# Four graph layers on one core: the last layer's node pass rebuilt, GpSimd taken out of the first two node passes

## The chip, the core and the metric

The kernel runs on one core of a Trainium2 chip, as one program. The metric is the time of the whole program on the device, in microseconds (us); less is better. TensorE does matmuls and transposes into PSUM, VectorE (DVE) and ScalarE (ACT) do element-wise work, GpSimd (POOL) does element-wise work and issues indirect DMAs, SyncE (SP) issues plain DMAs.

## What is computed

```python
h = relu(layernorm(x));  x = x + L0(h)   # PNA: two-sided aggregation over 12500 edges
h = relu(layernorm(x));  x = x + L1(h)   # GCN: sum of scaled neighbours, plus h, @ W.T + b
h = relu(layernorm(x));  x = x + L2(h)   # edge softmax over 16 values, summed, then a linear layer
h = relu(layernorm(x));  x = x + L3(h)   # two GAT convolutions, with self loops
```

There are 50000 nodes with 64 values each (padded to 51200) and 12500 edges, all float32. In L3 every node without edges still has its self loop: the first convolution gives it `elu(h @ W1 + b1)` (W1 is 64x256), the second multiplies that by W2 (256x64), to which two columns of attention logits are added here (66 in all).

## The kernel before

The program alternates between edge passes (98 blocks of 512 edges, gathered and scattered by indirect DMAs that GpSimd issues) and node passes (50 chunks of 128 x 16 nodes, a tile of 128x1024 values, double-buffered by `u = c % 2`). Every stage ends in a barrier of all engines, so the times of the stages add up. The stages around the change, in order:

- **The first node pass** (`pna_out_pass`, tiles `o_`). SyncE loads x, h and the two aggregates of a chunk. GpSimd forms `rest = x + ga + gb + base_b` (L1152 to L1154) and, later, `yb = y + gcn_b` (L1161). TensorE transposes h and multiplies it (L1091, L1104); ScalarE copies the transposed tile out of PSUM (L1099). VectorE adds product and rest into y (L1219), subtracts the mean (L897 to L899), makes the variance (L903 to L906) and the normalised rows `o_h` (L913) and `o_hs` (L1228), and adds the second product and yb into z (L1236). ScalarE squares (L921) and takes the root (L925). `interleaved` runs the first part of chunk c beside the last part of chunk c-1.
- **The sum pass** (`sum_pass`, tiles `gcn_`): for each block GpSimd issues four gathers and four scatters, TensorE transposes, VectorE scans, TensorE multiplies, and VectorE scales the rows by one `tensor_tensor` of 128x256 (L1769) into a single buffer.
- **The second node pass** (`gcn_out_pass`, tiles `e_`). GpSimd forms `x2 = xin + din` (L2072) and `xb = x2 + node_b` (L2073); VectorE waits for both, normalises x2, and adds product and xb into z (L2125) and ends (L2126). GpSimd's first step for chunk c waits for `z_made` of chunk c-2, and so comes behind VectorE's last step of that chunk.
- **The last layer's node pass** (`sums_out_pass`, tiles `v_`). A chunk is four units w of 512 nodes: w // 2 = v picks a half of the transposed tile, w % 2 = q the even or odd node of each pair (a transposed 128x512 tile has the 64 values of even nodes in rows 0 to 63 and those of odd nodes in rows 64 to 127). The first product (L2309) multiplies all 128 rows by `conv1_pair[:, q]`, in which the 64 rows of the other node are zero, once for each half f of the 256 hidden values. ScalarE makes exp and relu of it (L2227, L2228), VectorE min and sum (`v_g`, L2231), TensorE the second product with 8 matmuls per unit (L2319), VectorE takes it from PSUM (L2420). The logits (8 matmuls, L1104) and four copies of x, h and logits into `hx` complete a chunk; `ob = tx + hx` (L2427) is the output. GpSimd adds `bias2` to x into `hx` (L2290); for chunk c it waits until the stores of chunk c-2 have landed, those of `tx` and `ob` (L2365) among them.

In that pass each engine's work is written out by hand in `step(a, b)`, where b is the chunk being convolved and a the one being normalised. TensorE's order is logits, units 0 and 1 of the first product, second product of unit 0, unit 2, second product 1, unit 3, transposes of the next chunk, second products 2 and 3. There is one PSUM bank and one low, high and g tile for each f, two banks for the second product. The order is held by counting semaphores: a first product waits for `parts_made` (ScalarE has read the bank), a second product for `g_made` and `tx_made`.

Of the kernel before, what the change touches and what calls it, by code (L numbers as in the profile page):

```python
# [19 lines left out]
P = 128  # L20
D = 64
TB = 4
# [496 lines left out]
def make_constants(nc, c):  # L519
    class K:  # L520
        pass

    def sb(n, shape, dt=F32):
        return c.enter_context(nc.sbuf_tensor(n, shape, dt))

    K.ident, K.ones, K.zeros = sb("ident", [P, P]), sb("ones", [P, 512]), sb("zeros", [P, ZW])
    K.upper, K.lower, K.ones16 = sb("upper", [P, P], F16), sb("lower", [P, P], F16), sb("ones16", [P, P], F16)
    K.bins = sb("bins", [P, 512], F16)
    setup_constants(nc, K)
    return K  # L530
# [26 lines left out]
def pna_weights(nc, S, K, side, share, inp, shared):  # L557

    n = side.name
    with Stage(nc) as c:  # L560
# [28 lines left out]
        with nc.Block() as block:  # L589
# [6 lines left out]
            def _(dve):  # L596
# [26 lines left out]
                if share == 1:  # L623
                    link(dve.memset(shared.base_w2[:, :], 0.0))
# [237 lines left out]
def by_node(row, n):  # L862

    return row.unsqueeze(1).to_broadcast([P, CJ, n])
# [243 lines left out]
def pna_out_pass(nc, S, K, x, h, agg_a, agg_b, W, base_out, scaled_out):  # L1108
# [4 lines left out]
    with Stage(nc) as c:  # L1113
# [6 lines left out]
        def sem(x):  # L1120
# [3 lines left out]
        rest, y, yb, h1, hs, z = (two(x, [P, CJ, D]) for x in ("rest", "y", "yb", "h1", "hs", "z"))  # L1124
# [4 lines left out]
        own, rest_made, rest_own, y_ready, y_made, yb_made, h1_made, hs_made, z_ready, z_made = (sem(x) for x in (  # L1129
            "own", "rest_made", "rest_own", "y_ready", "y_made", "yb_made", "h1_made", "hs_made", "z_ready", "z_made"))  # L1130

        with nc.Block() as block:
# [10 lines left out]

            @block.gpsimd
            def _(pool):
                chain = Chain(pool, rest_own)

                def first(c, u, m):
                    ready(pool, loaded[u], m, 64)
                    if not (isinstance(c, int) and c < 2):  # L1150
                        pool.wait_ge(y_made, c - 1)
                    chain.link(pool.tensor_tensor(rest[u][:, :, :], xin[u][:, :, :], ga[u][:, :, 0:D], ALU.add))  # L1152
                    chain.link(pool.tensor_tensor(rest[u][:, :, :], rest[u][:, :, :], gb[u][:, :, 0:D], ALU.add))
                    pool.tensor_tensor(rest[u][:, :, :], rest[u][:, :, :], by_node(W.base_b[:, :], D), ALU.add  # L1154
                                       ).then_inc(rest_made, 1)

                def second(c, u, m):
                    ready(pool, y_made, c)
                    if not (isinstance(c, int) and c < 2):
                        pool.wait_ge(z_made, c - 1)  # L1160
                    pool.tensor_tensor(yb[u][:, :, :], y[u][:, :, :], by_node(W.gcn_b[:, :], D), ALU.add  # L1161
                                       ).then_inc(yb_made, 1)

                skewed(pool, pairs, first, second, chain)
# [46 lines left out]
            def _(dve):  # L1211
                chain = Chain(dve, own)

                def first(c, u, m):
                    ready(dve, y_ready, c)
                    ready(dve, rest_made, c)
                    if not (isinstance(c, int) and c < 2):
                        dve.wait_ge(yb_made, c - 1)
                    dve.tensor_tensor(y[u][:, :, :], by_pairs(p_y[:, :, :]), rest[u][:, :, :], ALU.add).then_inc(y_made, 1)  # L1219
# [12 lines left out]
                def second(c, u, m):  # L1232
                    ready(dve, z_ready, c)
                    ready(dve, yb_made, c)
                    before(dve, stored_z[u], m, 16)
                    dve.tensor_tensor(z[u][:, :, :], by_pairs(p_z[:, :, :]), yb[u][:, :, :], ALU.add).then_inc(z_made, 1)  # L1236
# [457 lines left out]
def sum_pass(nc, S, K, n, table, width, index, field, end_field, flags, weight, target, scale=None):  # L1694

    with Stage(nc) as c:
# [15 lines left out]
        with nc.Block() as block:  # L1712
# [39 lines left out]
            def _(dve):  # L1752
# [3 lines left out]
                def body(g, u, m):  # L1756
# [268 lines left out]
def gcn_out_pass(nc, S, K, base, delta, W, base_out, ends_out):  # L2025
# [4 lines left out]
    with Stage(nc) as c:  # L2030
# [3 lines left out]
        def sem(x):  # L2034
# [9 lines left out]
        own, pool_own, x2_made, h_made, z_ready, z_made = (sem(x) for x in (  # L2044
            "own", "pool_own", "x2_made", "h_made", "z_ready", "z_made"))
# [8 lines left out]
        with nc.Block() as block:  # L2054
# [8 lines left out]

            @block.gpsimd
            def _(pool):
                chain = Chain(pool, pool_own)

                def first(c, u, m):
                    ready(pool, loaded[u], m, 32)
                    if not (isinstance(c, int) and c < 2):  # L2070
                        pool.wait_ge(z_made, c - 1)
                    chain.link(pool.tensor_tensor(x2[u][:, :, :], xin[u][:, :, :], din[u][:, :, :], ALU.add))  # L2072
                    pool.tensor_tensor(xb[u][:, :, :], x2[u][:, :, :], by_node(W.node_b[:, :], D), ALU.add  # L2073
                                       ).then_inc(x2_made, 1)
                skewed(pool, pairs, first, nothing, chain)
# [1431 lines left out]
```

## Time and profile before

| | us |
|---|---|
| median of 3 runs | 12390.21 |
| lowest and highest of them | 12377.45, 12392.68 |
| the profiled execution, its own time | 12382.69 |
| its span in the profile | 12381.1 |
| mean granted TensorE clock, share of 2.4 GHz | 0.709 |

| stage | from | to | us |
|---|---|---|---|
| first node pass | 4010 | 4858 | 848 |
| sum pass | 4858 | 5957 | 1099 |
| second node pass | 5957 | 6672 | 715 |
| message pass | 6672 | 8450 | 1778 |
| last layer's node pass | 8450 | 9744 | 1294 |

The stage borders are the starts of the first DMA or instruction of each stage. What a change in one stage is worth is read from the time of one chunk in that stage, 50 times.

### The profile page before, as it was taken

To read this page: it belongs to the slowest core of one execution; us is meant where nothing else is said; L and a number is where in the kernel's file an instruction comes from. 1 tells how busy PE (TensorE), PEld (TensorE's weight loads), DVE (VectorE), ACT (ScalarE), POOL (GpSimd) and SP (SyncE) were. 2 spreads that over 40 slices of the span, in tenths; PEclk is the share of its full clock that TensorE was granted. 3 is DMA by queue.
4 is the path that set the end of the run, shared out by engine and by line. 5 is a ranking of instruction groups with operands and counts; after the bars stand their busy time and mean duration, and the time that the engine had idled before them with its cause. 6 is when DMAs were issued, how large, how long until landed. Compare 5 with 4: busy or idle time off the path is not lost. (4 is left out here: it accounts for less than half of the span.)

```text
span 12381.1 us, 132020 instructions
## 1 busy us (share of the span) xinstructions
PE 7545.6 (61%) x34206; PEld 5613.2 (45%) x34206; DVE 7636.7 (62%) x18396; ACT 3152.1 (25%) x5874; POOL 7637.9 (62%) x6674
## 2 busy tenths in 40 slices
PE   3566666654554454333455555557888888887776
PEld 2445555543444443222343222224666566665665
DVE  6978888876665996111454333334666677776665
ACT  0122222223333221000111000004556433332211
POOL 0077777766776666777435777772000477776777
PEclk8677777776666776555566666667888899997555
DMA  5344432222222453111232222222222222222222
GB/s 193 109 121 120 124 95 75 73 65 63 63 64 67 182 191 133 31 33 34 106 130 83 33 33 34 34 33 80 107 109 109 82 68 68 71 70 67 73 74 68
DMA packets 740706, 1042.34 MB, mean 84 GB/s; under 512 B 296012, under 2 KB 435323, under 8 KB 732884
## 3 DMA queue, kind: packets, MB, share of 16 engines
q1 hardware_dynamic: 431188, 598.10, 15.4%
q0 software_dynamic: 251408, 208.17, 8.4%
q10 hardware_dynamic: 57600, 230.22, 4.6%
q8 instruction: 204, 3.34, 0.1%
q14 instruction: 306, 2.51, 0.1%
HBM read 625.43 MB, written 436.10 MB: 86 GB/s over the span
## 5 line engine op out<-in xcount | busy, mean ns | idle before, releaser
L1495 PE MATMUL s2d_p_row<-s2d_at,s2d_hot_turned 128*128 128x208 f16 x3136 | 554.5, 367 | 773.8 <-DVE s2d_found L1659 773.0
L1390 POOL DMA_INDIRECT s2d_ends<-h,index_a x784 | 812.1, 1036 | 238.8 <-issue 237.2
L1866 POOL DMA_INDIRECT m_got<-ends,index_a x784 | 751.9, 959 | 238.8 <-issue 216.8
L1495 PEld LDWEIGHTS s2d_p_row<-s2d_at,s2d_hot_turned 128*128 128x128 f16 x3136 | 421.8, 140 | 881.1 <-issue 448.4
L2290 POOL TENSOR_TENSOR v_hx<-v_x,weights_bias 128x1024 f32<-128x1024 f32 x50 | 118.1, 2364 | 1132.1 <-DMA out_nodes<-v_ob 1122.9
L1855 POOL DMA_INDIRECT base<-m_rows,m_target x392 | 657.5, 1677 | 123.6 <-issue 118.9
L1976 DVE TENSOR_TENSOR m_m<-m_p_m,m_got 128x64 f32<-128x64 f32 x98 | 22.0, 225 | 1034.8 <-DMA m_got<-ends,index_a 1034.8
L1923 PE MATMUL m_p_o<-weights_sum_w,m_tot 16*128 16x64 f32 x784 | 187.0, 415 | 651.7 <-ACT m_tot L1950 651.7
L1915 PE MATMUL m_p_tot<-m_same,m_factors 128*16 128x512 f32 x784 | 561.0, 883 | 9.4 <-DVE m_factors L2008 8.3
L2231 DVE SCALAR_TENSOR_TENSOR v_g<-v_elu_low,v_elu_high 128x512 f32<-128x512 f32 x400 | 348.2, 890 | 345.0 <-ACT v_elu_high L2228 290.2
L693 POOL DMA_INDIRECT d2s_ends<-msgs,index_b x392 | 457.3, 1167 | 164.4 <-issue 116.7
L1305 POOL DMA_INDIRECT gcn_delta<-gcn_rows,index_a x392 | 468.9, 1196 | 123.2 <-issue 118.9
L701 POOL DMA_INDIRECT agg_b<-d2s_rows,index_b x392 | 393.8, 1005 | 230.5 <-DVE d2s_rows L846 165.6
L2309 PE MATMUL v_p_f<-v_t_t,weights_conv_pair 128*128 128x512 f32 x800 | 503.3, 751 | 38.7 <-ACT v_elu_high L2228 34.6
L1405 POOL DMA_INDIRECT rows_b<-keys_rows,s2d_rank x392 | 428.7, 1094 | 136.0 <-issue 115.8
L2518 POOL DMA_INDIRECT tx<-a_rows,index_a x392 | 424.3, 1082 | 138.7 <-issue 118.3
L1923 PEld LDWEIGHTS m_p_o<-weights_sum_w,m_tot 16*128 16x128 f32 x784 | 171.7, 319 | 744.6 <-issue 744.6
L2319 PE MATMUL v_p_o<-weights_conv,v_g 128*128 128x66 f32 x3200 | 427.4, 292 | 123.6 <-issue 102.8
L2319 PEld LDWEIGHTS v_p_o<-weights_conv,v_g 128*128 128x128 f32 x3200 | 411.6, 208 | 196.8 <-issue 192.9
L2530 POOL DMA_INDIRECT a_pair<-hx,a_src_half x392 | 383.6, 979 | 169.8 <-issue 118.8
L1760 DVE TENSOR_TENSOR_SCAN gcn_sums<-gcn_fl,gcn_last,gcn_vals 64x512 f32<-64x512 f32 x98 | 125.3, 1278 | 585.2 <-ACT gcn_vals L1748 585.2
L3037 POOL DMA_INDIRECT b_got<-tx,index_a x392 | 390.5, 996 | 143.0 <-issue 118.9
(512 smaller groups left out, 24440.8 us busy)
## 6 DMA issues: line engine op xcount, KB each, us to landing
hx<-v_hx ACTq DMA_DIRECT2D x50, 1152.0 KB
s2d_fl<-flags_a SPq DMA_DIRECT2D x98, 512.0 KB
d2s_fl<-flags_b SPq DMA_DIRECT2D x98, 512.0 KB
tx<-v_tx ACTq DMA_DIRECT2D x50, 528.0 KB
agg_a<-zeros POOLq DMA_DIRECT2D x25, 1040.0 KB, 41.9
agg_b<-zeros SPq DMA_DIRECT2D x25, 1040.0 KB, 5.4
o_ga<-agg_a SPq DMA_DIRECT2D x50, 520.0 KB
o_gb<-agg_b SPq DMA_DIRECT2D x50, 520.0 KB
```

Of the source, the lines that this page charges most:

```text
L693: pool.indirect_dma_start(ends[:, k, j, :], None, table, slots_of(index, f, g, k)).then_inc(gathered[k], 16)
L701: pool.indirect_dma_start(aggregates, slots_of(index, end_field, h, k), rows[:, k, :], None, bounds_check=S.NP - 1, oob_is_err=False).then ...
L1305: pool.indirect_dma_start(self.target[0], slots_of(self.index, self.target[1], h, k), self.rows[:, k, :], None, bounds_check=S.NP - 1, oob ...
L1390: pool.indirect_dma_start(ends[g % NG][:, k, j, :], None, table, slots_of(index, j, g, k)).then_inc(gathered[g % NG][k], 16)
L1405: pool.indirect_dma_start(rows_out[:, :], bass.IndirectOffsetOnAxis(rank[h % NR][:, k:k + 1], 0), keys.rows[:, h, k, :], None).then_inc(pl ...
L1495: ins = pe.matmul(p_row[:, i, 0:S.HI], hot_turned[u][:, j, k * P:(k + 1) * P], at[u][:, w, j, :], start=(w == 0 and j == 0), stop=(w == 1 ...
L1855: pool.indirect_dma_start(node_rows, bass.IndirectOffsetOnAxis(target[h % NG][:, k:k + 1], 0), rows[h % 2][:, k, :], None, compute_op=ALU. ...
L1866: pool.indirect_dma_start(got[g % NG][:, k, j, :], None, ends, slots_of(index, 1 - j, g, k)).then_inc(gathered[g % NG], 16)
L1915: ins = pe.matmul(p_tot[0:MSG, :], factors[u][:, k, :], same[u][:, k, :], start=(k == 0), stop=(k == TB - 1))
L2309: pe.matmul(p_f[f][:, :], W.conv1_pair[:, w % 2, f * P:(f + 1) * P], turn.out[:, w // 2, :, :].rearrange("p a b -> p (a b)"), start=True, ...
L2319: ins = pe.matmul(p_o[w % 2][:, i * NW2:(i + 1) * NW2], g[f][:, i * P:(i + 1) * P], W.conv2[:, f, :], start=(f == 0), stop=(f == HALVES - 1))
L2518: pool.indirect_dma_start(tx, slots_of(index, 2, h, k), rows[h % NR][:, k, 0:NW2], None, bounds_check=S.NP - 1, oob_is_err=False).then_inc ...
```

## The change

In the first two node passes the GpSimd block is taken out. Its additions of a bias are folded into what is already written: the tables `agg_b` and `gcn_delta`, which were filled with zeros in an earlier stage, are filled with the bias rows `fill_b` and `fill_g` by the same DMAs, and edges add theirs on top (in the PNA pass through the row `minus0`, in the sum pass through four `scalar_tensor_tensor` instructions in place of one `tensor_tensor`). The additions that are left go to VectorE. `node_b` in the second node pass stays an addition, on VectorE, behind `norm.center`.

In the last layer's node pass, chunks are no longer looped over but written out, the first product uses rows 0 to 63 of the weights with the even nodes and rows 64 to 127 with the odd ones, into a bank for each (f, q), and the order of each engine's work is new. The logits go into a part of the bank of the transposes. In the diff's new code e is the chunk, v the half and q the node of the pair.

```diff
 # first node pass, VectorE
                 def first(c, u, m):
+                    ready(dve, loaded[u], m, 64)
+                    chain.link(dve.tensor_tensor(rest[:, :, :], xin[u][:, :, :], ga[u][:, :, 0:D], ALU.add))
+                    chain.link(dve.tensor_tensor(rest[:, :, :], rest[:, :, :], gb[u][:, :, 0:D], ALU.add))
                     ready(dve, y_ready, c)
-                    ready(dve, rest_made, c)
...
-                    dve.tensor_tensor(z[u][:, :, :], by_pairs(p_z[:, :, :]), yb[u][:, :, :], ALU.add).then_inc(z_made, 1)
+                    dve.tensor_tensor(z[u][:, :, :], by_pairs(p_z[:, :, :]), y[u][:, :, :], ALU.add).then_inc(z_made, 1)
 # sum pass, VectorE
-                        ins = dve.tensor_tensor(rows.rows[:, :, :], p_o[:, :, :],
-                                                scale[:, bass.ds(g, 1), :].rearrange("p a k -> p (a k)")
-                                                .unsqueeze(2).to_broadcast([P, TB, D]), ALU.mult)
+                        for k in range(TB):
+                            ins = dve.scalar_tensor_tensor(rows.rows[:, k, :], p_o[:, k, :],
+                                                           scale[:, bass.ds(g, 1), k:k + 1].rearrange("p a k -> p (a k)"),
+                                                           K.fill_g[:, 0, :], ALU.mult, ALU.add)
 # second node pass, VectorE
                 def first(c, u, m):
+                    ready(dve, loaded[u], m, 32)
+                    dve.tensor_tensor(x2[u][:, :, :], xin[u][:, :, :], din[u][:, :, :], ALU.add).then_inc(x2_made, 1)
                     ready(dve, x2_made, c)
                     norm.center(dve, chain.link, c, x2[u][:, :, :])
+                    chain.link(dve.tensor_tensor(xb[u][:, :, :], x2[u][:, :, :], by_node(W.node_b[:, :], D), ALU.add))
 # last layer's node pass, TensorE
+                def convolve1(e, v):
                     for f in range(HALVES):
+                        if e or v:
+                            pe.wait_ge(parts_made[f], 4 * e + 2 * v)
+                        for q in range(2):
+                            at = slice(q * D, (q + 1) * D)
+                            pe.matmul(p_f[f][q][:, :], W.conv1[at, f * P:(f + 1) * P],
+                                      ht[e % 2][at, v, :, :].rearrange("p a b -> p (a b)"), start=True, stop=True
+                                      ).then_inc(f_ready[f], 1)
+
+                def convolve2(e, v):
+                    for q in range(2):
+                        if e or v:
+                            pe.wait_ge(tx_made, 4 * e + 2 * v + q - 1)
                         for f in range(HALVES):
+                            pe.wait_ge(g_made[f], 4 * e + 2 * v + q + 1)
...
+                turn(0)
+                for e in range(CH):
+                    logits(e)
+                    convolve1(e, 0)
+                    if e:
+                        convolve2(e - 1, 1)
+                    convolve1(e, 1)
+                    if e + 1 < CH:
+                        turn(e + 1)
+                    convolve2(e, 0)
+                convolve2(CH - 1, 1)
 # ScalarE
+                for e in range(CH):
+                    elus(e, 0, 0)
+                    if e + 1 < CH:
+                        norm.square(act, e + 1)
+                    elus(e, 0, 1)
+                    store_h(e)
+                    if e + 1 < CH:
+                        norm.root(act, e + 1)
+                    elus(e, 1, 0)
+                    if e:
+                        store_t(e - 1)
+                    elus(e, 1, 1)
+                    if e + 1 < CH:
+                        take_turned(e + 1)
+                        copy_h(e + 1)
 # VectorE
+                for e in range(CH):
+                    if e + 1 < CH:
+                        center(e + 1)
+                    take_logits(e)
+                    units(e, 0, 0)
+                    if e + 1 < CH:
+                        norm.variance(dve, link, e + 1)
+                    units(e, 0, 1)
+                    if e + 1 < CH:
+                        normed(e + 1)
+                    if e:
+                        take(e - 1, 1)
+                        add_x(e - 1)
+                    units(e, 1, 0)
+                    units(e, 1, 1)
+                    take(e, 0)
```

`elus(e, v, f)` makes exp and relu for q = 0 and 1, and `units(e, v, f)` the two g tiles, each of which waits for the second product that last read it (`o_ready[q]`). `take_turned` copies the transposed tile from PSUM. `copy_h(e)` waits for GpSimd's `x_put(e)`, which still waits for both stores of chunk e-2; `store_t(e-1)` waits for `out_made(e-1)` of `add_x`.

## Rows read from the trace of the kernel before

**Rows 1.** Windows of two stages: us, busy us and instructions by engine, clock, DMA.
```profile
4021.00:4860.00 839.00, 412.21 (x2392) 376.44 (x2392) 761.22 (x551) 173.23 (x299) 521.42 (x200) 0.73 0.49 184
8440.00:9745.00 1305.00, 1106.94 (x5200) 776.79 (x5200) 778.90 (x1107) 768.27 (x1150) 122.00 (x53) 0.82 0.27 106
```

**Rows 2.** Groups of instructions, first node pass, 4100 to 4800 us.
```profile
L1228 DVE TENSOR_TENSOR o_hs<-o_h,o_norm_inv 128x1024 f32<-128x1024 f32 x43 | 130.3, 3031 | 3.6
...
L903 DVE TENSOR_SCALAR o_norm_var<-o_ga 128x16 f32<-128x16 f32 x42 | 78.3, 1864 | 0.0
```

**Rows 3.** Timeline of the first node pass's last chunk, after GpSimd's last instruction.
```profile
4841.19 0.17 DVE L903 TENSOR_SCALAR o_norm_var<-o_ga 128x16 f32<-128x16 f32 x1
...
4843.93 0.23 ACT L925 ACTIVATE o_norm_dev<-o_norm_var 128x32 f32<-128x32 f32 x1 [1.56 <-DVE o_norm_var L906]
...
4845.83 1.23 DVE L1228 TENSOR_TENSOR o_hs<-o_h,o_norm_inv 128x1024 f32<-128x1024 f32 x1
...
4847.09 1.23 DVE L1236 TENSOR_TENSOR o_z<-o_p_z,o_yb 128x1024 f32<-128x1024 f32 x1
```

**Rows 4.** Timeline, first node pass, middle.
```profile
4511.43 1.07 ACT L1099 COPY o_t_t<-o_t_p 128x512 f32<-128x512 f32 x2 [1.24 <-issue]
...
4512.56 3.54 PE L1104 MATMUL o_p_y<-weights_base_w,o_t_t 128*128 128x128 f32 x16 [6.26 <-ACT o_t_t L1099]
```

**Rows 5.** Timeline, second node pass.
```profile
6270.20 1.22 DVE L897 TENSOR_REDUCE e_norm_sum<-e_x 128x16 f32<-128x1024 f32 x1 [4.88 <-POOL e_xb L2073]
...
6278.90 0.41 DVE L2126 TENSOR_TENSOR e_ends<-e_p_z,weights_msg_b 128x256 f32<-128x256 f32 x1
...
6284.27 1.22 DVE L897 TENSOR_REDUCE e_norm_sum<-e_x 128x16 f32<-128x1024 f32 x1 [4.95 <-POOL e_xb L2073]
```

**Rows 6.** Instructions of tile o_y: count, ns min/median/max, first and last start.
```profile
L1219 DVE TENSOR_TENSOR o_y<-o_p_y,o_rest x50: 1224/1225/1226, 4025.7 to 4836.3; 128x1024 f32<-128x1024 f32 x50
```

**Rows 7.** The same of tile e_z.
```profile
L2125 DVE TENSOR_TENSOR e_z<-e_p_z,e_xb x100: 679/686/692, 5982.8 to 6666.6; 128x512 f32<-128x512 f32 x100
```

**Rows 8.** The same of tile v_hx.
```profile
L2408 DVE COPY v_hx<-v_p_al x100: 279/282/292, 8470.1 to 9714.6; 128x128 f32<-128x128 f32 x100
```

**Rows 9.** Timeline, last layer's node pass, one chunk and a half.
```profile
9030.98 3.56 PE L1104 MATMUL v_p_al<-weights_al_w,v_t_t 128*128 128x32 f32 x16
...
9031.76 1.22 DVE L2427 TENSOR_TENSOR v_ob<-v_tx,v_hx 128x1024 f32<-128x1024 f32 x1
...
9037.21 2.36 POOL L2290 TENSOR_TENSOR v_hx<-v_x,weights_bias 128x1024 f32<-128x1024 f32 x1 [23.66 <-DMA out_nodes<-v_ob]
...
9042.78 1.93 PE L2309 MATMUL v_p_f<-v_t_t,weights_conv_pair 128*128 128x512 f32 x4
...
9044.55 1.90 PE L2319 MATMUL v_p_o<-weights_conv,v_g 128*128 128x66 f32 x16
...
9045.01 1.22 DVE L913 SCALAR_TENSOR_TENSOR v_hd<-v_norm_off,v_norm_inv 128x1024 f32<-128x1024 f32 x1
...
9046.81 0.69 DVE L2231 SCALAR_TENSOR_TENSOR v_g<-v_elu_low,v_elu_high 128x512 f32<-128x512 f32 x1 [0.57 <-ACT v_elu_high L2228]
...
9048.57 0.43 DVE L2420 TENSOR_TENSOR v_tx<-v_p_o,weights_conv_sum 128x264 f32<-128x264 f32 x1
...
9052.89 1.08 ACT L2354 COPY v_hx<-v_hd 128x1024 f32<-128x1024 f32 x1
```

**Rows 10.** Windows of 2 us in the same pass (columns as in rows 1).
```profile
9026.00:9028.00 2.00, 0.19 (x2) 0.22 (x3) 1.54 (x3) 1.92 (x3) 0.00 (x0) 1.00 0.00 0
9028.00:9030.00 2.00, 2.00 (x12) 2.00 (x11) 0.06 (x1) 0.00 (x0) 0.00 (x0) 0.53 0.00 0
```

**Rows 11.** Instructions of tile s2d_part (columns as in rows 6).
```profile
L1603 DVE SCALAR_TENSOR_TENSOR s2d_part<-s2d_p_o,counts_a,s2d_minus x392: 268/284/285, 668.8 to 2744.8; 128x64 f32<-128x64 f32 x196
```

**Rows 12.** Timeline of the sum pass between the first two node passes.
```profile
5410.31 0.42 DVE L1769 TENSOR_TENSOR gcn_rows<-gcn_p_o,counts_a 128x256 f32<-128x256 f32 x1 [3.21 <-DMA gcn_delta<-gcn_rows,index_a]
...
5414.38 1.03 POOL L1305 DMA_INDIRECT gcn_delta<-gcn_rows,index_a  x1 [0.30 <-issue]
```

More of the change, by code:

```diff
@@ L1142, in _ @@
                 skewed(sp, pairs, first, nothing)
[L1144 to L1164, printed above, removed]
             @block.tensor
@@ L2062, in _ @@
                 skewed(sp, pairs, first, nothing)
[L2064 to L2075, printed above, removed]
             @block.tensor
@@ L2257, in sums_out_pass @@
-        p_al = c.enter_context(nc.psum_tensor(f"{n}_p_al", [P, CJ // 2, 4 * HEADS], F32))
-        p_o = [c.enter_context(nc.psum_tensor(f"{n}_p_o{v}", [P, 512], F32)) for v in range(2)]
-        turn = Turner(nc, c, f"{n}_t")
+        x3, hx, tx = two("x3", [P, CJ, D]), two("hx", [P, CJ, HX]), two("tx", [P, CJ, NW2])
+        hd, ob = two("hd", [P, CJ, D]), two("ob", [P, CJ, D])
+        ht = two("ht", [P, 2, QUADS, P])
+        low, high, g = ([[sb(f"{x}{f}{q}", [P, BS]) for q in range(2)] for f in range(HALVES)] for x in ("low", "high", "g"))
@@ L2362, in store_t @@
-                def store_t(c, u):
-                    ready(act, out_made, c)
-                    for src, dst in ((tx, tx_out), (ob, out)):
-                        act.dma_start(chunk(S, dst, c), src[u][:, :, :]).then_inc(stored_t[u], 16)
-                def store_last(c, u, m):
-                    if not (isinstance(c, int) and c == 0):
-                        store_t(c - 1, 1 - u)
-                def step(a, b):
-                    on(b, store_last)
-                    on(b, elus, 0)
-                    on(a, lambda c, u, m: norm.square(act, c))
-                    on(b, elus, 1)
-                    on(b, store_h)
-                    on(a, lambda c, u, m: norm.root(act, c))
-                    on(b, elus, 2)
-                    on(a, copy_turned)
-                    on(b, elus, 3)
-                    on(a, copy_h)
@@ L2383, in _, with elus @@
-                interleaved(act, pairs, step)
-                store_t(S.CH - 1, 1)
+                def elus(e, v, f):
+                    for q in range(2):
+                        i = 4 * e + 2 * v + q
+                        act.wait_ge(f_ready[f], i + 1)
+                        if i >= 2:
+                            act.wait_ge(g_made[f], i - 1)
+                        bias = W.bias1[:, f:f + 1]
+                        act.activation(low[f][q][:, :], p_f[f][q][:, :], ACT.Exp, bias=bias)
+                        act.activation(high[f][q][:, :], p_f[f][q][:, :], ACT.Relu, bias=bias).then_inc(parts_made[f], 1)
@@ new lines, in _ @@
+                norm.square(act, 0)
+                norm.root(act, 0)
+                take_turned(0)
+                copy_h(0)
+                for e in range(CH):
+                    elus(e, 0, 0)
[12 more added lines that the diff above has]
+                        copy_h(e + 1)
@@ L2445, in _, with units @@
-                interleaved(dve, pairs, step, chain)
+                def units(e, v, f):
+                    for q in range(2):
+                        i = 4 * e + 2 * v + q
+                        dve.wait_ge(parts_made[f], i + 1)
+                        if i >= 2:
+                            dve.wait_ge(o_ready[q], i // 2)
+                        dve.scalar_tensor_tensor(g[f][q][:, :], low[f][q][:, :], 1.0, high[f][q][:, :], ALU.min, ALU.add
+                                                 ).then_inc(g_made[f], 1)
@@ L2448, in gat1_pass @@
+                take(CH - 1, 1)
+                add_x(CH - 1)
 def gat1_pass(nc, S, K, hx, index, flags, W, tx, slots, al_own):
```

259 lines of the change are left out of this document (120 added, 139 removed).

## The prediction, made before the changed kernel was run

> **What bounds the kernel now.** The page gives no single bound: PE, VectorE and GpSimd are each busy 61 to 62% of the span, and its chain that ended last holds only the last scatters. So I went stage by stage, with windows, then groups by line, then the timeline of one chunk.
>
> In the first node pass VectorE is busy 761 of 839 us [rows 1]: it sets the pace. But its durations are not its own. The same 128x1024 `o_hs` takes 3.03 us in the middle and 1.23 us in the last chunk, where GpSimd is done; the 128x16 clamp L903 takes 1.86 against 0.17 [rows 2, 3]. VectorE waits inside its instructions while GpSimd runs an element-wise one. A chunk takes (4836.3-4025.7)/49 = 16.54 us [rows 6].
>
> In the second node pass the two engines take turns. VectorE starts a chunk at 6270.20, ends it at 6279.31, and then waits 4.95 us for GpSimd's two additions, which had waited for VectorE's last step [rows 5]. A chunk takes (6666.6-5982.8)/49 = 13.96 us [rows 7].
>
> In the last layer's node pass TensorE is busy 1107 of 1305 us, ScalarE 768, at a mean granted clock of 0.82 [rows 1]. That is a mixture of 2.4 and 1.2 GHz: 36% of the time is at the low level. It is at 1.00 while TensorE does 0.19 us of work in 2 us (it waits for g tiles), and falls in the next 2 us [rows 10]. The logits then take 3.56 us [rows 9], the first product follows, and ScalarE and VectorE wait for both. A chunk takes (9714.6-8470.1)/49 = 25.40 us [rows 8].
>
> **First node pass, part by part.** GpSimd's four additions go. Two come to VectorE. Durations are those of the last chunk, where a pass over 128x1024 costs 1.26 us start to start (4847.09-4845.83) [rows 3]. One cycle: from ScalarE's root to the end of z 4.4 us (4843.93 to 4848.32), then rest twice, y and the sum 4 x 1.26 = 5.0, a small one 0.2, the difference 1.2, and from L903 to the next root 2.7 (4841.19 to 4843.93): 13.5 us. Is y's product there in time? ScalarE copies the transposed tile 1.24 us after the root's end, and 1.13 us later TensorE starts 3.54 us of product at 1.2 GHz [rows 4]: ready 6.2 us after the root's start, when VectorE wants it at 4.4 + 2.5 = 6.9. Cover of 0.7 us; if the transposes or loads come late it is gone. I take 13.6, with 13.4 and 14.8 (the product 1.3 us late) as ends. Gain 49 x 2.94 = 144, with the first chunk 145 us (85 to 155). Each chunk still moves the same DMAs, now within 13.6 us: 184 GB/s [rows 1] becomes 224.
>
> The Trainium skill (Advanced Engine Details and Errata, VectorE Performance Modes, Mode Summary) says that VectorE's second SBUF port is shared with GpSimd, so that they block each other. The long and short durations of the same instruction above agree.
>
> **Second node pass.** GpSimd's 4.96 us of a chunk go. VectorE gets x2, 1.26 us. It also gets xb, placed after the centering, where it waits for ScalarE's square anyway (1.1 us, an estimate: from L903 to the root is 2.7 us in rows 3, less a pass of 1.26 and a small one and gaps); it costs 0.15 there, and 1.26 if that cover weren't. New chunk: 9.11 + 1.26 + 0.15 + 0.1 = 10.6 us, at most 11.7. Gain 49 x 3.36 = 165, and 3.5 in the first chunk, which no longer waits for two GpSimd additions: 168 us (115 to 175). TensorE has a whole chunk to make z's product.
>
> **Sum pass and set-up.** Four `scalar_tensor_tensor` of 128x64 at 0.285 [rows 11] replace one of 0.42: +0.7 us in a block. The rows are begun at 5410.31 and GpSimd scatters them at 5414.38, after gathers that it issues without a pause [rows 12]; 3.6 us of slack cover it, except in the last block (+1 us). The fills are the same DMAs with another source; building the sources is four small VectorE instructions, +2 us. Were the slack gone: 98 x 0.7 = 70 us.
>
> **Last layer's node pass.** A cycle of the new order, from the first exp of chunk e at 0, all at 2.4 GHz. Two first products take 1.93 us [rows 9], so four need 3.6 in a row. Now they alternate between array halves. A float32 product is two records on one half, so a record can run beside one of the next product and no more: five steps instead of eight, 2.3 us. The first exp starts when the first product is out, 1.1 us in, so the four end at 1.2. Second products of the previous half: 2 x 1.9 -> 5.0. VectorE's second g tile, freed by the last of them, 0.7 -> 5.7; variance 1.26 + 0.2 -> 7.15; root 0.25, hidden behind two g tiles -> 8.45; reciprocal and h, 1.5 -> 10.0; two takes (0.43) -> 10.9; `add_x` 1.25 -> 12.2 [rows 9]. Here is the new order's long wait: `store_t` of chunk e-1 is issued only now, and from `ob`'s end to GpSimd's start are 4.2 us (9032.98 to 9037.21); GpSimd 2.35; then `copy_h(e+1)` 1.05, behind which the next chunk's exps are queued on ScalarE: 19.8 us. Over a bound of work: ScalarE's 768/50 = 15.4.
>
> TensorE meanwhile: done with the first products of the second half at 7.1, idle to 10.05 for `h`, transposes 1.0, second products 3.8 -> 14.9, idle to 16.8 for the copy, logits 1.9, and 1.1 to the first exp: 19.8 too. Both idle stretches are as long as the one after which the clock fell in rows 10, so I expect low stretches. With transposes and second products at half clock (2.0 + 7.2) TensorE is at 19.3, logits and first product put the next exp at 22.3; with the logits low too (3.56), at 24. I take 21.7, nearer to the mixed case, since the mean clock before was mixed as well. Gain 49 x 3.7 = 181 us (70 at 24, 265 at 20).
>
> That two half-array products overlap is in no row of this case. Without overlap the second g tile comes 1.2 us later and the chain ends at 21.0, in the mixed clock 24: the bounds above hold it. The Trainium skill (TensorEngine Tiling (Array Packing), Key Properties) says that different tiles load and multiply in parallel, and that a change of tiling mode drains TensorE. By the first the sum is the one above; the second speaks against it, since every chunk changes mode four times. If each change showed a tail of 0.2 us (1.93 less four equal steps of 0.43), two of them on the chain, it would be 0.4 us a chunk, 20 us in all.
>
> **Sum.** Against the profiled execution: 12382.7 - 145 - 168 - 181 + 3 = 11892. The median of the runs is 7.5 us above the profiled one, the lowest 5 below: I say 11895.
>
> **Rivals.**
> (a) As forecast, mixed clock, halves overlapping: 11895, its own range 11840 to 11950. Chance 0.50.
> (b) The denser pass keeps the clock at 2.4 GHz: 20.0 us a chunk, 11810. For it: VectorE's and TensorE's waits shrink. Against it: the two idle stretches. 0.17.
> (c) The halves do not overlap: 24 us, 12005. For it: no row shows two matmuls at once. 0.20.
> (d) The last layer's pass gains nothing, since the stall for store, GpSimd and `copy_h`, with GpSimd now blocking VectorE's g tiles and centering (2.35 us each chunk), and low clock take all: 25.4 to 28 us, 12070 to 12200. 0.10.
> (e) Slower: TensorE at 1.2 GHz throughout and no overlap. Its work is then logits 3.6, first products 2 x 7.0, transposes 2, second products 4 x 3.6: 34 us a chunk, +420, against the 310 that the other passes give: 12495. It decides from 31.7 us a chunk. 0.02; another 0.01 for ending within the noise.
>
> That the change does nothing in the first two passes I exclude: the removed instructions are on VectorE's own path there.
>
> **How the numbers follow.** Range 11790 to 12040: it takes in (a), (b), (c) and the ends of the small terms, and leaves out (d), (e) and the tails. About 0.2% (25 us) is what a measurement of this kernel can tell. Only (e) is not faster: faster 0.97, same 0.01, slower 0.02.
>
> **What would show it.** `o_hs` and L903 at 1.23 and 0.17, y starts 13.6 us apart; L897 of the second pass 10.6 us apart, with no idle time before it; logits copies L2408 21.7 us apart; 128x512 matmuls of the two halves starting less than 0.43 us apart in turn; ScalarE idle before `copy_h`, released by GpSimd, and GpSimd released by the store of `ob`; the clock low after the transposes. Wrong if the first pass waits for y's product (PE ends last there), or if TensorE is never idle in the last pass.

## The result, and the profile after

| | us |
|---|---|
| before, median (lowest to highest) | 12388.13 (12377.45 to 12392.68) |
| changed, median of 4 runs | 12030.05 (12012.91 to 12058.05) |
| ratio, 95% interval | 0.9714 [0.9693, 0.9736] |
| changed, profiled execution; its span | 12018.75; 12016.9 |

The change makes the kernel 2.9% faster: some 360 us, where 490 had been forecast. (The program handles more than "What is computed" says, twice the nodes and four times the edges: 100000 nodes, padded to 102400 = 50 x 128 x 16, and 50000 edges, in 98 blocks of 512.) All windows, groups and timelines below have the columns of the same views before. Windows over the first node pass and the last layer's node pass answer to [rows 1]:

```profile
4021.00:4735.00 714.00, 408.72 (x2402) 374.30 (x2400) 589.54 (x651) 173.62 (x300) 4.70 (x5) 0.76 0.59 218
8159.00:9380.00 1221.00, 1063.44 (x5200) 839.15 (x5200) 724.46 (x1107) 766.12 (x1150) 119.65 (x50) 0.66 0.30 114
```

VectorE has 100 instructions more in the first stage and is busy 172 us less. In the last stage TensorE does the same number of products in 44 us less, but its mean clock has fallen from 0.82 to 0.66. The same tiles as in [rows 6 to 8], with first and last start, give the time of a chunk:

```profile
L1202 DVE TENSOR_TENSOR o_y<-o_p_y,o_rest x50: 1223/1225/1226, 4027.0 to 4707.0; 128x1024 f32<-128x1024 f32 x50
L2098 DVE TENSOR_TENSOR e_z<-e_p_z,e_xb x100: 678/686/693, 5851.1 to 6375.0; 128x512 f32<-128x512 f32 x100
L2404 DVE COPY v_hx<-v_p_t x100: 278/281/292, 8178.6 to 9348.0; 128x128 f32<-128x128 f32 x100
```

| time of a chunk, us | before | forecast | after | 49 chunks, gain |
|---|---|---|---|---|
| first node pass, (4707.0-4027.0)/49 | 16.54 | 13.6 | 13.88 | 130 (forecast 144) |
| second node pass, (6375.0-5851.1)/49 | 13.96 | 10.6 | 10.69 | 160 (165) |
| last layer's, (9348.0-8178.6)/49 | 25.40 | 21.7 | 23.87 | 75 (181) |

The three gains make 365 us, and the two spans differ by 364.2. Of the 125 us that are missing from the forecast's gain, 106 are in the last row, 14 in the first and 5 in the second.

**First node pass.** Groups of VectorE's instructions, 4100 to 4640 us, beside [rows 2, 3]:

```profile
L1211 DVE TENSOR_TENSOR o_hs<-o_h,o_norm_inv 128x1024 f32<-128x1024 f32 x39 | 47.8, 1225 | 3.1
...
L907 DVE TENSOR_SCALAR o_norm_var<-o_ga 128x16 f32<-128x16 f32 x38 | 6.4, 167 | 0.0
```

Their means were 3031 and 1864 ns while GpSimd worked beside them; now they are 1225 and 167 in every chunk. The timeline of one chunk, which answers to [rows 4]:

```profile
4439.98 1.23 DVE L1199 TENSOR_TENSOR o_rest<-o_x,o_ga 128x1024 f32<-128x1024 f32 x1 [0.41 <-DVE o_z L1218]
...
4451.56 3.76 PE L1108 MATMUL o_p_y<-weights_base_w,o_t_t 128*128 128x128 f32 x16 [4.26 <-ACT o_t_t L1103]
...
4453.82 1.23 DVE L1199 TENSOR_TENSOR o_rest<-o_x,o_ga 128x1024 f32<-128x1024 f32 x1
```

VectorE goes from one step to the next with no wait for y's product, which ends at 4455.3, 1.0 us before `o_y` would start (after two passes of 1.26 from 4453.82). Every second chunk, at the turn of the loop, it stands still for 0.41 us, 0.2 us a chunk.

**Second node pass**, beside [rows 5]:

```profile
6100.28 1.22 DVE L901 TENSOR_REDUCE e_norm_sum<-e_x 128x16 f32<-128x1024 f32 x1
...
6102.89 1.22 DVE L2087 TENSOR_TENSOR e_xb<-e_x,weights_node_b 128x1024 f32<-128x1024 f32 x1
6103.00 1.06 ACT L925 ACTIVATE e_norm_sq<-e_norm_off 128x1024 f32<-128x1024 f32 x1 [3.45 <-DVE e_norm_off L903]
6104.16 1.22 DVE L909 TENSOR_REDUCE e_norm_var<-e_norm_sq 128x16 f32<-128x1024 f32 x1
```

The wait of 4.9 us is gone, and `e_xb` lies where VectorE would have waited for the square that ends at 6104.06.

**Sum pass.** In its timeline, beside [rows 11, 12], the four instructions take 0.86 us together, and GpSimd starts to scatter them 3.97 us after their start:

```profile
5336.18 0.86 DVE L1752 SCALAR_TENSOR_TENSOR gcn_rows<-gcn_p_o,counts_a,fill_g 128x64 f32<-128x64 f32 x4 [3.31 <-DMA gcn_delta<-gcn_rows,index_a]
5340.15 1.02 POOL L1287 DMA_INDIRECT gcn_delta<-gcn_rows,index_a  x1 [0.30 <-issue]
```

From the first to the last start of `gcn_rows` the pass takes 1074.5 us, where it took 1071.7.

**Last layer's node pass**, beside [rows 9]. One chunk at the low level of the clock, and the start of the next at the high one:

```profile
8702.75 3.79 PE L2295 MATMUL v_p_f<-v_ht,weights_conv 64*128 64x512 f32 x8
...
8706.47 7.09 PE L2307 MATMUL v_p_o<-weights_conv,v_g 128*128 128x66 f32 x32
...
8710.25 0.69 DVE L2413 SCALAR_TENSOR_TENSOR v_g<-v_low,v_high 128x512 f32<-128x512 f32 x1 [5.11 <-PE v_p_o L2307]
...
8719.16 1.23 DVE L2428 TENSOR_TENSOR v_ob<-v_tx,v_hx 128x1024 f32<-128x1024 f32 x1
...
8724.58 2.35 POOL L2265 TENSOR_TENSOR v_hx<-v_x,weights_bias 128x1024 f32<-128x1024 f32 x1 [25.32 <-DMA out_nodes<-v_ob]
...
8724.77 1.97 PE L2285 MATMUL v_p_t<-weights_al_w,v_ht 128*128 128x32 f32 x16
...
8726.67 1.99 PE L2295 MATMUL v_p_f<-v_ht,weights_conv 64*128 64x512 f32 x8
...
8727.02 1.05 ACT L2347 COPY v_hx<-v_hd 128x1024 f32<-128x1024 f32 x1 [2.30 <-POOL v_hx L2265]
```

Four half-array products (eight records) take 1.99 us at 2.4 GHz, hardly more than two full ones before (1.93, [rows 9]): the halves do run side by side. At 1.2 GHz they take 3.79. The store of `ob`, GpSimd and `copy_h` follow one another as forecast (4.2, 2.35, 1.05 us). Windows before and in that chunk answer to [rows 10]:

```profile
8658.00:8660.00 2.00, 0.54 (x4) 0.00 (x0) 1.97 (x4) 1.98 (x5) 0.00 (x0) 1.00 0.96 401
8660.00:8662.00 2.00, 1.77 (x4) 0.30 (x4) 1.18 (x4) 1.97 (x3) 0.00 (x0) 0.59 0.30 119
8662.00:8720.00 58.00, 54.62 (x216) 43.99 (x217) 29.66 (x48) 33.86 (x51) 4.71 (x2) 0.50 0.25 96
8722.00:8724.00 2.00, 2.00 (x20) 2.00 (x20) 0.69 (x1) 2.00 (x5) 0.00 (x0) 1.00 0.94 378
```

Here is what the forecast did not have. The clock falls behind an idle stretch of 1.5 us, as in [rows 10], but it then stays at 0.50 for 58 us, over two chunks, in which TensorE is busy 94% of the time. From 8702 to 8716 it is never idle, with half-array and full-array products in turn, and still at 0.50. At 8722, in the second products, it is back at 1.00.

### The profile page after: what moved, and what is told of

Its sections match the earlier page's. It is cut to its first block and busy times, and to the rows that moved or that the text cites. A ratio compares the mean times of both kernels' runs of the same rounds, so it can differ in the third digit from the quotient of the medians.

```text
span 12016.9 us, 129968 instructions
## 1 busy us (share of the span) xinstructions
PE 7497.0 (62%) x34206; PEld 5668.7 (47%) x34206; DVE 7572.3 (63%) x18894; ACT 3152.8 (26%) x5874; POOL 6890.5 (57%) x6374
## 5 line engine op out<-in xcount | busy, mean ns | idle before, releaser
L1280 POOL DMA_INDIRECT gcn_got<-scaled,index_a x392 | 377.5, 963 | 840.6 <-POOLq L64 721.4
L2413 DVE SCALAR_TENSOR_TENSOR v_g<-v_low,v_high 128x512 f32<-128x512 f32 x400 | 304.2, 790 | 447.2 <-PE v_p_o L2307 442.4
L2307 PEld LDWEIGHTS v_p_o<-weights_conv,v_g 128*128 128x128 f32 x3200 | 530.6, 263 | 71.7 <-issue 46.2
L2307 PE MATMUL v_p_o<-weights_conv,v_g 128*128 128x66 f32 x3200 | 537.8, 348 | 10.4 <-DVE v_tx L2421 10.4
L1715 PE MATMUL gcn_p_t<-ident,gcn_got 128*64 128x128 f32 x392 | 154.1, 394 | 532.5 <-DMA gcn_got<-scaled,index_a 398.6
```

Of the source, the lines that this page charges most:

```text
L2307: ins = pe.matmul(p_o[q][:, i * NW2:(i + 1) * NW2], g[f][q][:, i * P:(i + 1) * P], W.conv2[:, f, :], start=(f == 0), stop=(f == HALVES - 1))
```

## The experiments

Two theories for the 2.2 us a chunk that the last layer's pass is over the forecast. **A**: stretches without work lower the clock, as the prediction has it, and the chain store, GpSimd, `copy_h` makes them. **B**: products on 64 rows lower it themselves, also where TensorE is never idle. B2, its rival in the test of B, is that TensorE's busy time alone decides. All runs below changed parts of that pass alone, but for the last. The table has the time of a chunk, from first and last start of `v_hx`, and the mean clock from 8200 to 9120 us (8200 to 9700 for `e5_one_half`). The ratios are to the kernel before, which ran beside each of them, with medians of 12368 to 12388.

| run | first product | fillings | buffers | chunk | clock | median | ratio |
|---|---|---|---|---|---|---|---|
| the change | halves | none | 2 | 23.87 | 0.67 | 12030 | 0.9714 [0.9693, 0.9736] |
| e2_full_rows | full | none | 2 | 23.38 | 0.86 | 11988 | 0.9689 [0.9673, 0.9705] |
| e3_fill_idle | halves | 8 | 2 | 22.25 | 0.80 | 11926 | 0.9638 [0.9622, 0.9654] |
| e6_full_fill | full | 8 | 2 | 23.44 | 0.86 | 11981 | 0.9689 [0.9673, 0.9706] |
| e4_third_buffer | halves | none | 3 | 23.49 | 0.68 | 11998 | 0.9697 [0.9681, 0.9713] |
| e5_one_half | one half | none | 2 | 31.74 | 0.53 | 12404 | 1.0026 [1.0013, 1.0039] |
| e7_full_fill_third | full | 8+6 | 3 | 20.52 | 1.00 | 11845 | 0.9581 [0.9565, 0.9597] |
| e10_full_both_fills | full | 8+6 | 2 | 20.44 | 0.99 | 11833 | 0.9568 [0.9552, 0.9584] |
| e12_halves_both_fills | halves | 8+6 | 2 | 20.44 | 0.92 | 11847 | 0.9568 [0.9555, 0.9581] |
| e9_halves_fill_third | halves | 8+6 | 3 | 20.08 | 0.94 | 11817 | 0.9555 [0.9539, 0.9571] |
| e11_halves_more_fill | halves | 16+12 | 3 | 20.28 | 1.00 | 11820 | 0.9562 [0.9546, 0.9578] |

The rows differ by little. The four executions of the change span 45 us, which is 0.9 us a chunk, and its last pass takes 23.87 us a chunk in one trace and 24.19 in that of `e1_only_v`, where its code is the same. So a difference of 0.3 to 0.5 us a chunk between two rows is clear only where their intervals part.

**Do the parts add up?** The kernel before with the new `sums_out_pass` alone.

> The kernel before with only the last layer's node pass of the changed one. The stages are parted by barriers, so the changed kernel's gain should be a sum: by the traces' chunk times 130 us of it from the first node pass, 162 from the second, 75 from the last. Then this kernel takes 12388 - 75 = 12313 us, between 12290 and 12335. Rival: the stages are not independent (other addresses, another clock in later stages), then it lies outside that.

12305.36 us (12280.44 to 12306.1), ratio 0.994 [0.9923, 0.9956], 24.19 us a chunk. The last layer's part alone is worth 0.6%, some 63 us against its own runs of the kernel before, where 75 had been expected. That the two other passes give the rest is what the stage times say; no run had them alone.

**Full rows in the new order.**

```diff
-    pe.matmul(p_f[f][q][:, :], W.conv1[at, f * P:(f + 1) * P],
-              ht[e % 2][at, v, :, :].rearrange("p a b -> p (a b)"), ...)
+    pe.matmul(p_f[f][q][:, :], W.conv1_pair[:, q, f * P:(f + 1) * P],
+              ht[e % 2][:, v, :, :].rearrange("p a b -> p (a b)"), ...)
```

> The changed kernel, in which the first product of the last pass again uses all 128 rows and zero-padded weights, all else kept. Theory A (what costs is time at the 1.2 GHz clock, which comes from TensorE's idle stretches): first products take twice as long, 2 x 1.7 us more a chunk at 2.4 GHz and 2 x 3.4 at 1.2, partly hidden: 25 to 29 us a chunk, 12090 to 12290 us, clock of the pass 0.6 to 0.8. Theory B (the 64-row products themselves lower the clock): the granted clock of the pass goes back to 0.8 or more and the chunk is not longer than 24 us, 12030 us or less.

0.9689, its interval overlapping that of the change; a chunk takes 23.38 us instead of 23.87. So the half-array products, as they stand in the change, gain nothing over full rows. Twice 1.7 us of TensorE's work came back (3.65 for 1.99) and the pass is no longer for it, since the clock went from 0.67 to 0.86. That is B's branch. But full rows leave low stretches too: windows of that kernel show the clock fall after 2 us with 0.80 us of work, in which TensorE waited 1.77 us for the transposed tile before the logits. That is A's part.

```profile
8622.00:8624.00 2.00, 0.80 (x8) 0.81 (x8) 2.00 (x5) 1.14 (x3) 1.05 (x1) 1.00 0.14 51
8624.00:8626.00 2.00, 2.00 (x12) 1.70 (x12) 1.93 (x4) 0.27 (x1) 1.64 (x1) 0.69 0.03 8
8626.00:8628.00 2.00, 2.00 (x4) 0.75 (x3) 1.33 (x3) 1.46 (x3) 0.00 (x0) 0.50 0.57 152
```

**One idle stretch filled.** Eight float16 products of constants before the transposes, into a bank that these overwrite; nothing reads them.

```diff
                     if e + 1 < CH:
+                        for _ in range(8):
+                            pe.matmul(p_t[:, 1, :, :].rearrange("p a b -> p (a b)"), K.ones16[:, :], K.bins[:, :],
+                                      start=True, stop=True)
                         turn(e + 1)
```

> The changed kernel, with eight float16 128x512 matmuls of constants (into a bank that the transposes overwrite) put before the transposes in the last pass, where TensorE waits for h. Theory A: the clock of the pass rises from 0.66 to 0.85 or more and a chunk falls from 23.9 to 20 to 21.5 us: 11840 to 11910. Theory B or C (the chain of store, GpSimd and copy_h sets the pace): 12030 or slower, since at 1.2 GHz the eight take 3.4 us.

22.25 us a chunk at 0.80, 100 us less than the change. Work that computes nothing buys 0.9%, so the idle stretch counts; but clock and time fall short of A's branch (0.85, 20 to 21.5 us), so it is not all. At that clock the chunk is near the 21.7 forecast for a mean of 0.82.

**The chain of the store.** Three tiles each for `hx`, `tx` and `ob`, so that GpSimd waits for the stores of chunk e-3.

```diff
-                    if e >= 2:
-                        pool.wait_ge(stored_h[u], 16 * (e // 2))
-                        pool.wait_ge(stored_t[u], 32 * (e // 2))
+                    if e >= 3:
+                        pool.wait_ge(stored_h[e % 3], 16 * (e // 3))
+                        pool.wait_ge(stored_t[e % 3], 32 * (e // 3))
```

> The changed kernel with three buffers instead of two for hx, tx and ob in the last pass, so that GpSimd's addition for chunk e waits for the stores of chunk e-3 and copy_h does not wait for GpSimd. Theory A: ScalarE's 2.2 us wait before copy_h is off the path while TensorE is slow, gain of 0 to 0.7 us a chunk: 11995 to 12030. Theory C (that chain sets the pace, 19.8 us of it counted): gain of 1.5 to 3 us a chunk: 11880 to 11955.

23.49 us, 0.38 less, and 11998 us: A's branch, not C's, but the intervals of the ratios overlap, so that this gain is not clear of noise. `copy_h`, which had waited 112.2 us in 46 chunks, waits for GpSimd no more; in the chain's place stands the wait for the first product. Waits from 8200 to 9300 us (total, times, longest), first of the change, then of this kernel:

```profile
ACT v_hx L2347 <- POOL v_hx L2265: 112.2, 46, 3.7
ACT v_low L2332 <- PE v_p_f L2295: 108.1, 29, 7.7
```
```profile
ACT v_low L2333 <- PE v_p_f L2296: 201.6, 47, 6.6
```

**Only one half of the array.** Both products of a pair read rows 0 to 63, so odd nodes get the hidden values of even ones. The instructions are the same in number and shape; none can overlap.

```diff
-    pe.matmul(p_f[f][q][:, :], W.conv1[at, f * P:(f + 1) * P], ht[e % 2][at, v, :, :]...
+    pe.matmul(p_f[f][q][:, :], W.conv1[0:D, f * P:(f + 1) * P], ht[e % 2][0:D, v, :, :]...
```

> The changed kernel, in which both first products of a pair use rows 0 to 63 (so the odd nodes of the last pass get the even nodes' hidden values: part of the computation is replaced). Same number and size of 64-row products, but they cannot overlap, so TensorE is busy as long as with full rows, with half of the rows at work. Theory B (64-row products count as less activity and so keep the clock low): the clock of the pass stays at 0.7 or below and a chunk takes 26 us or more, since the products are now long and slow: 12120 us or more. Rival B2 (full rows raised the clock only because they kept TensorE busy for longer, without gaps): the clock is 0.82 to 0.88 as with full rows and the time is that of full rows, 23.4 us a chunk, 11990 us.

31.74 us a chunk. The window over the pass, windows around one fall of the clock, and the group of first products:

```profile
8200.00:9700.00 1500.00, 1494.06 (x4900) 1072.10 (x4898) 672.87 (x1034) 733.07 (x1088) 110.56 (x47) 0.53 0.23 87
```
```profile
8466.00:8468.00 2.00, 2.00 (x6) 0.63 (x4) 1.97 (x5) 1.25 (x2) 0.00 (x0) 1.00 0.02 9
8468.00:8470.00 2.00, 0.81 (x6) 0.63 (x6) 1.93 (x4) 1.99 (x5) 0.00 (x0) 0.93 0.00 0
8470.00:8704.00 234.00, 234.00 (x736) 167.84 (x736) 99.99 (x156) 110.80 (x166) 16.47 (x7) 0.50 0.23 86
```
```profile
L2295 PE MATMUL v_p_f<-v_ht,weights_conv 64*128 64x512 f32 x755 | 643.7, 1025 | 0.0
```

TensorE is busy 1494 of 1500 us and at 0.53. B2 falls: busy time alone does not bring the clock up, with 64 rows at work for 43% of that time (643.7 of 1494). But the trace says more of B than that. From 8464.5 to 8468.2 the products on one half run at 1.00. The clock falls when TensorE has been idle for 1.19 us, and then stays at 0.50 for 234 us without a pause. All five falls in this window come behind such a pause. So the 64-row products do not bring a high clock down here; they keep a low one from rising. Read in steps of 0.5 us (low is a mean clock under 0.75), the change and the kernel with full rows fit this (low stretches that end in the window):

| run, window | falls | TensorE idle shortly before each | low stretches: median, longest |
|---|---|---|---|
| e2_full_rows, 8200 to 9120 | 40 | 0.8 us or more | 7, 7 us |
| the change, 8200 to 9120 | 24 | 1.4 us or more | 14, 62 us |
| e5_one_half, 8200 to 9700 | 5 | 1.2 us or more | 236, 369 us |

Of rival (e) of the prediction this run has both conditions, the low clock nearly throughout and no overlap; it ends at the 31.7 us from which the prediction said that the change would be lost, at a ratio of 1.0026.

**Full rows and the filling.** `e2_full_rows` and `e3_fill_idle` together.

> Full rows with zero-padded weights, and the eight idle-filling matmuls before the transposes. Both measures raised the clock, to 0.86 and 0.81. If they add: clock 0.95 or more, a chunk of 21 to 22 us, 11870 to 11930 us. If the chain of store, GpSimd and copy_h (20 us plus what the longer first products cost) sets the pace from here: 22 to 22.5 us, 11925 to 11950. If the filling now stands in front of the transposes with no gap to fill: slower than full rows alone, 12000 or more.

A miss: 23.44 us at 0.86, nothing on top of full rows. The other idle stretch remained, that before the logits (TensorE waits for `v_ht` 69.1 us in 39 chunks, 8200 to 9120), and the clock fell behind it (39 falls, each with 1.6 us idle shortly before). So the effects of rows and of the first stretch don't add.

**Both stretches filled.** Full rows, the 8 fillings, 6 more before the logits, and the third buffer.

```diff
                     convolve2(e, 0)
+                    if e + 1 < CH:
+                        pe.wait_ge(parts_made[0], 4 * (e + 1))
+                        for _ in range(6):
+                            pe.matmul(p_f[0][0][:, :], K.ones16[:, :], K.bins[:, :], start=True, stop=True)
```

> The same, with the third buffer for hx, tx and ob, and six more idle-filling matmuls in front of the logits (into a bank of the first product that ScalarE has read). With the clock at 1.0 the chain of store, GpSimd and copy_h is the next bound, and the third buffer takes it away: 18.5 to 20.5 us a chunk, 11750 to 11850 us. Rival: TensorE's own work (18.6 us with full rows, and 14 fillings of 0.21) is the bound: 21.5 us or more, 11900 or more.

20.52 us, clock 1.00, 11845 us, at the edge of what was expected and far from its rival. Then the same with the half-array products, with full rows and two buffers, and with halves and twice the fillings:

> The changed kernel (first products on the two array halves) with all the additions of e7: 8 filling products before the transposes, 6 before the logits, a third buffer. The fillings multiply constants and are read by nobody. If the 64-row products lower the granted clock even where TensorE is hardly ever idle (theory B), the clock of the pass stays below 0.9 and a chunk takes 21.2 to 22.8 us against 20.5 of e7: 11880 to 11960. If only idle stretches lower it (theory A), the clock is 0.95 or more and the overlapped products gain up to twice 1.7 us of TensorE work a chunk: 19.5 to 20.5 us, 11790 to 11845.

> e7 without the third buffer: full 128-row products and both fillings. If the third buffer only took the 0.4 us of the chain that it took alone (e4), 20.9 us a chunk and 11865. If with the clock at 2.4 GHz ScalarE's wait for the stores is what ends last, as the prediction's chain of 19.8 us has it, more: 21.5 to 22.5 us, 11895 to 11945.

> e9 with 16 and 12 fillings in place of 8 and 6. If the low clock of e9 comes from what idle time is left, the clock rises and a chunk is shorter than e9's by 0.5 us or more (under 11920). If it comes from the 64-row products, the clock hardly moves (by less than 0.05) and the added fillings, 14 more by about 0.22 us, lengthen TensorE's path where it ends last: same as e9 or up to 1.5 us a chunk longer.

Windows from 8200 to 9120 us, of `e7_full_fill_third`, then `e9_halves_fill_third`, then `e11_halves_more_fill`:

```profile
8200.00:9120.00 920.00, 894.52 (x5280) 632.90 (x5280) 636.80 (x987) 680.59 (x1028) 110.89 (x45) 1.00 0.36 135
```
```profile
8200.00:9120.00 920.00, 845.03 (x5388) 588.27 (x5386) 653.97 (x1008) 696.50 (x1053) 110.32 (x46) 0.94 0.36 138
```
```profile
8200.00:9120.00 920.00, 913.83 (x6009) 635.95 (x6009) 679.25 (x1002) 695.07 (x1050) 113.45 (x45) 1.00 0.36 138
```

`e9_halves_fill_third` came out as A had it, 20.08 us and 11817 (its clock of 0.94 just under A's 0.95), and `e11_halves_more_fill` reaches 1.00, with no fall in this window: two overlapping half-array products do not hold the clock down once the idle stretches are filled. `e9_halves_fill_third` still has 28 falls, each with 0.6 us idle or more shortly before, but no low stretch over 14 us. The fillings use all rows; whether they act by closing the pause or by ending low stretches sooner, these runs do not part. `e10` stayed under even its first branch, 20.44 us where 20.9 stood: with full rows the third buffer gives nothing. `e11` fits neither branch: the clock rose by 0.06, and a chunk is 0.2 us longer, not shorter. With 28 fillings TensorE is busy 99% of the time (913.83 of 920 us), so that more of them lengthen its work.

**Halves, fillings, two buffers.**

> The changed kernel with both fillings (8 products before the transposes, 6 before the logits) and nothing else: two buffers, half-array products. The prediction's chain runs from the store of the output over GpSimd to the copy of h, 19.8 us at 2.4 GHz. If the third buffer did nothing in e9 either, as full rows showed (e10 20.44 and e7 20.52 us a chunk): 20.0 to 20.3 us a chunk, 11805 to 11835. If the faster chunk of the half rows makes that chain end last: 20.6 to 21.5 us, 11845 to 11890.

20.44 us, 11847 us: between the two. Waits from 8200 to 9120 us of this kernel, then of `e9_halves_fill_third`:

```profile
DVE v_g L2420 <- PE v_p_o L2307: 262.6, 169, 6.4
ACT v_hx L2354 <- POOL v_hx L2265: 123.7, 45, 4.6
```
```profile
DVE v_g L2421 <- PE v_p_o L2308: 256.8, 182, 3.7
ACT v_low L2340 <- PE v_p_f L2296: 118.2, 46, 3.2
ACT v_low L2340 <- issue: 79.1, 45, 2.3
```

The wait for the store's chain is there, 2.7 us a chunk, and its removal gives 0.36, as in `e4_third_buffer`: behind it stands the wait for the first product (2.6 us). Here too the intervals overlap, and with full rows (`e7`, `e10`) it gives nothing. The best ratio is that of `e9_halves_fill_third`, 4.5% below the kernel before and 1.6% below the change by their ratios; its interval overlaps those of `e7`, `e10`, `e11` and `e12`, so which of the five is best stays open.

**GpSimd beside VectorE again.** The changed kernel, and in the first node pass GpSimd does four additions of 128x1024 a chunk, at the places of the old ones, on tiles that nothing else touches.

```diff
+                    for _ in range(3):
+                        chain.link(pool.tensor_tensor(idle[2][:, :, :], idle[0][:, :, :], idle[1][:, :, :], ALU.add))
```

> The changed kernel, with the four element-wise instructions per chunk of 128x1024 that GpSimd had in the first node pass put back, on tiles of their own that nobody reads; VectorE waits for none of them. If the two block each other inside their instructions: VectorE's instructions with two operands in SBUF and the small clamps take 2 to 3 us where they meet GpSimd, and a chunk goes from 13.9 to 17 to 20 us, 12180 to 12330 us. If only VectorE's list of instructions counts: 13.9 us, 12030 us.

One run, 12286.32 us; `o_y` starts from 4031.2 to 4969.7, so 19.15 us a chunk instead of 13.88. Groups from 4100 to 4900 us:

```profile
L917 DVE SCALAR_TENSOR_TENSOR o_h<-o_norm_off,o_norm_inv 128x1024 f32<-128x1024 f32 x41 | 109.3, 2667 | 1.4
L907 DVE TENSOR_SCALAR o_norm_var<-o_ga 128x16 f32<-128x16 f32 x42 | 97.4, 2318 | 0.0
...
L1220 DVE TENSOR_TENSOR o_rest<-o_x,o_ga 128x1024 f32<-128x1024 f32 x42 | 51.5, 1225 | 9.2 <-DVE o_z L1239 8.5
```
```profile
L1162 POOL TENSOR_TENSOR o_idle<-o_idle 128x1024 f32<-128x1024 f32 x124 | 328.9, 2652 | 366.4 <-DMA o_gb<-agg_b 360.0
```

VectorE reads nothing that GpSimd writes, and a clamp of 128x16 goes from 167 to 2318 ns. Not every instruction is held: the reduction L909 at 4512.25 takes its 1.22 us while GpSimd is inside its three additions (8.06 us from 4506.54). Each of GpSimd's four blocks VectorE for 1.3 us on average ((19.15-13.88)/4).

## Why the prediction was right or wrong

**Direction and mechanism of the node passes: right.** First pass 13.88 against 13.6, second 10.69 against 10.6; 0.2 us of what is over in the first is the turn of the loop, which the sum left out. `e8_gpsimd_beside` shows the cause as the prediction gave it. The cover of y's product held with 1.0 us (forecast 0.7), and `e_xb` hid behind the square. The Trainium skill's note on the port shared by GpSimd and VectorE's two-port instructions (Advanced Engine Details and Errata, VectorE Performance Modes, Mode Summary) agrees with that run, 2667 against 1225 ns for `o_h`.

**Sum pass: right.** 0.86 us in place of 0.42 (forecast 1.14), hidden before the scatter; the pass is 3 us longer in all (forecast 1).

**Overlap of the halves: right, and under-sized.** 1.99 us for four products, where 2.3 stood in the sum: the eight records take four steps of 0.43, not five. Rival (c) falls. Its price was right in size, 24 us a chunk, for another reason, the clock. And the overlap was worth nothing in the change, where full rows do as well (`e2_full_rows`). Of the drain at a change of mode, which the Trainium skill states (TensorEngine Tiling (Array Packing), Key Properties), no row here shows a price: in `e9_halves_fill_third` the logits, the half-array products and the full-array second products start at 8706.27, 8708.17 and 8710.09 us and last 1.97, 1.99 and 3.79, so that none starts after the one before it has ended.

**The clock of the last layer's pass: the step that failed.** It reads "I take 21.7, nearer to the mixed case, since the mean clock before was mixed as well". The low level was put only on the transposes and second products after an idle stretch, and ended there; the mean of 0.82 was carried over. Measured: 0.66, and a chunk of 23.87, at the forecast's own all-low end of 24. The falls come behind idle stretches, as the prediction had it (filling one gives 1.6 us, `e3_fill_idle` against the change). What it did not have is that the low level then outlasts the chunk, up to 62 us, when the first products use 64 rows; with full rows in the same order it lasts 7 us at most and the mean is 0.86 for 0.67. The two don't add, as `e6_full_fill` shows. The sum of works and waits did better: with the stretches filled, at 0.92 to 1.00, a chunk takes 20.1 to 20.5 us (forecast 20.0 at 2.4 GHz, without fillings), and at 0.80 it takes 22.25.

**The range: right, in part by luck.** The median of 12030 lies 10 us inside the upper end, and two of the four executions, 12041 and 12058, lie above it. Against the point of 11895 it is 135 us too slow, and it is nearest to rival (c) at 12005, whose mechanism fell. What held it was the low-clock end of 24 us, to which the prediction gave no chance of its own.

**The chain of the store: right in its places, over-rated.** The waits are there, but the third buffer gives 0.4 us a chunk at most, and not clear of noise, where the forecast had the chain set the pace.

**Open.** Why a low stretch lasts longer with 64-row products: the runs show that it does, not by what measure; no run gave `e5_one_half` the fillings. Nor was the store tried on another queue: ScalarE's exps wait 1.8 us behind its issue (79.1 us, 45 times). And ScalarE loads a table twice in each chunk, for the root and back for the exp, 1.28 us each (L929 and L2332, 39 times from 8200 to 9120 in the change); no run tried to spare them.

## What to carry to other kernels

Where TensorE's clock is mixed, a change that shortens its work or makes it narrower must be costed with the clock it will then have; here a low clock came back late where the products used 64 rows, and that took the saving of the overlap back. First see what the stage costs with the clock held up, by filling its idle stretches with products that nobody reads: here that was worth 180 us (12030 to 11847), more than twice the 75 us of the rebuilt pass itself. And an element-wise instruction moved to an idle GpSimd is not free if VectorE is the bound.

## What had not been expected

- TensorE busy for 234 us without a pause at a clock of 0.50, with 64-row products in 43% of its time, after a single pause of 1.2 us.
- Two float32 half-array products side by side cost no more than one full one: 8 records in 1.99 us, 4 full ones in 1.93.
- Eight float16 products of constants, 2.1 us of TensorE's time in each chunk (85.9 us in 41 chunks), shortened the chunk by 1.6 us.
